# Row sums of a softmax by four accumulating ScalarE copies in place of one VectorE reduction

### What is the reference?

```python
xn = layernorm(x)                                  # (1, 2048, 256)
k, q, v = (einsum('ihd,bpd->biph', W, xn) for W in (W_K, W_Q, W_V))
scores = einsum('biph,biqh->biqp', k, q)           # causal mask, scale 1/sqrt(128)
attn = softmax(masked / sqrt(128), axis=-1)        # the row sums are its denominator
z = einsum('biqp,biph->biqh', attn, v)
s = einsum('df,bqf->bqd', W_O, z_flat)
g = silu(base(xn) + routed_lora(xn))               # 8 experts, rank 16
out = x + s * g
```

### What was edited?

ScalarE makes the row sums: for each quarter of the transposed `colsum` it copies 128 columns of the PSUM bank onto themselves and accumulates them into one column of `sums`. VectorE waits for all four and takes the reciprocal, which also frees the auxiliary bank. The three order strings were searched anew, so all jobs around these moved too.

```diff
+                elif isinstance(job, Sums):          # ScalarE
+                    act.wait_ge(aux_full, job.aux + 1)
+                    for q in range(TB):
+                        src = aux[job.aux % AUX_BANKS][:, q * P:(q + 1) * P]
+                        nc.scalar.activation(src, src, ACT.Copy,
+                                             accum_out=sums[:, job.gi % 2, q:q + 1]).then_inc(sums_ready, 1)
...
                 elif isinstance(job, Sums):          # VectorE
-                    dve.wait_ge(aux_full, job.aux + 1)
-                    nc.vector.reduce_sum(sums[:, job.gi % 2, :],
-                                         aux[job.aux % AUX_BANKS].rearrange("p (t n) -> p t n", t=TB), axis=AX)\
-                      .then_inc(aux_free, 1)
-                    dve.wait_ge(aux_free, job.aux + 1)
-                    nc.vector.reciprocal(rinv[:, job.gi % 2, :], sums[:, job.gi % 2, :]).then_inc(rinv_ready, 1)
+                    dve.wait_ge(sums_ready, TB * (job.gi + 1))
+                    nc.vector.reciprocal(rinv[:, job.gi % 2, :], sums[:, job.gi % 2, :]).then_inc(aux_free, 1)
+                    rinv_freed = job.aux + 1
                 elif isinstance(job, Out):
                     dve.wait_ge(aux_full, job.aux + 1)
                     if job.half == 0:
-                        dve.wait_ge(rinv_ready, job.gi + 1)
+                        dve.wait_ge(aux_free, rinv_freed)
...
 SCHEDULE = (
-    "w V00 Pk02 V10 w M0202 Pk03 M0212 w z7 V01 s7 | Pq03 | o70 o71 | v M0222 | M0311 v | v M0232 | S0 v M0313 "
+    "w Pk03 Pk02 V10 w M0202 Pq03 M0212 w z7 V01 s7 | V00 | o70 o71 | M0222 v | v | M0313 v M0232 | M0302 v M0311 "
...
```

More of the change, by code:

```diff
@@ L101 @@
 SCHEDULE = (
[10 rows of a table removed]
[10 rows of a table added]
 )
 START = (
-    "m0 n0 m1 n1 N00 N10 m2 Pk00 N01 Pq00 N11 M0020 M0000 M0010 M0030 n2 Pq01 m3 M0110 n3 N02 V01 Pk01 M0130 "
-    "M0111 M0100 M0101 M0120 M0131 "
+    "m0 m1 n0 n1 N00 N10 m2 Pk00 N01 Pq00 N11 M0020 M0000 M0010 n2 M0030 Pq01 m3 n3 M0130 V00 V01 N02 Pk01 M0111 "
+    "M0101 M0131 M0100 M0121 M0110 "
 )
 FIRST = (
[10 rows of a table removed]
[10 rows of a table added]
 )
@@ L280, in attention_layer @@
         sum_done = sem("sum_done")
-        rinv_ready = sem("rinv_ready")
+        sums_ready = sem("sums_ready")
         z_full = sem("z_full")
@@ L693, in _ @@
             finals = 0
-            waiting = []
+            waiting, rinv_freed = [], 0
             for job in plan:
```

### Where does the old version spend its time?

The page is one execution under the profiler, slowest core; times in us unless marked ns, Lnnn a source line. Parts: engine busy times, 40 slices in busy tenths (PEclk is TensorE's granted clock), DMA queues, the critical chain, the costliest instruction groups (busy, mean ns, idle before and its releaser), DMA issues.

```text
span 1387.4 us, 23197 instructions
## 1 busy us (share of the span) xinstructions
PE 1355.0 (98%) x7340; PEld 1156.6 (83%) x7340; DVE 1254.3 (90%) x2636; ACT 1100.5 (79%) x2459; POOL 892.7 (64%) x765
## 2 busy tenths in 40 slices
PE   5999999999999999999999999999999999999997
PEld 3788888888788888888888887988888888888987
DVE  6789998999899998989989999899989999889988
ACT  2688887888788897788877888788878889778675
POOL 5456784567566674666745777556766658476566
PEclk9999999999999999999999999999999999999999
DMA  3100001010100101100010000100011000010103
GB/s 99 32 16 16 16 9 46 9 17 16 31 24 9 24 8 32 31 17 8 17 39 17 16 16 8 47 9 17 15 32 24 16 17 9 23 36 16 24 9 107
DMA packets 30137, 33.74 MB, mean 24 GB/s; under 512 B 11072, under 2 KB 17728, under 8 KB 30016
## 3 DMA queue, kind: packets, MB, share of 16 engines
q1 hardware_dynamic: 30016, 32.26, 9.7%
HBM read 30.02 MB, written 2.23 MB: 23 GB/s over the span
## 4 chain that ended last, share of the span: by engine, by line
PE 81%; DVE 13%; ACT 3%; issue 2%; POOL 1%; DMA 0%; ACTq 0%; DVEq 0%
PE ps L327 25%; PE ps L329 24%; PE ps L328 24%; PE ps L841 7%; DVE p_lo L662 5%; DVE partmax L709 3%; PE ps L898 2%; DVE acc L751 1%; DVE z_lo L731 1%; ACT p_hi L604 1%; POOL acc L484 1%; DVE sums L735 1%; ACT ps L574 0%; ACT z_hi L609 0%; ACT probs L603 0%
## 5 line engine op out<-in xcount | busy, mean ns | idle before, releaser
L514 POOL TENSOR_TENSOR colsum<-colsum,probs 128x512 f32<-128x512 f32 (+3 forms) x512 | 640.0, 1250 | 207.9 <-ACT probs L603 176.1
L662 DVE TENSOR_TENSOR p_lo<-probs,p_hi 128x512 fp32r<-128x512 f32 (+3 forms) x640 | 576.3, 905 | 12.8 <-ACT p_hi L604 11.6
L603 ACT ACTIVATE probs<-ps 128x512 f32<-128x512 f32 (+3 forms) x640 | 345.6, 540 | 179.7 <-PE ps L329 174.8
L604 ACT ACTIVATE p_hi<-ps 128x512 fp32r<-128x512 f32 (+3 forms) x640 | 346.3, 541 | 0.0
L574 ACT ACTIVATE ps<-maxrow 128x512 f32<-128x512 f32 (+3 forms) x576 | 315.3, 547 | 0.0
L709 DVE TENSOR_REDUCE partmax<-ps 128x1 f32<-128x512 f32 x384 | 255.5, 679 | 2.7 <-PE ps L841 2.5
L327 PE MATMUL ps<-p_hi,v_hi 128*128 128x512 f32 (+3 forms) x640 | 238.0, 372 | 5.0 <-DVE p_lo L662 3.8
L327 PE MATMUL ps<-qT_hi,kT_hi 128*128 128x512 f32 (+3 forms) x640 | 237.8, 371 | 0.0
L329 PE MATMUL ps<-qT_hi,kT_lo 128*128 128x512 f32 (+3 forms) x640 | 233.0, 364 | 0.0
L328 PE MATMUL ps<-qT_lo,kT_hi 128*128 128x512 f32 (+3 forms) x640 | 232.9, 364 | 0.0
L328 PE MATMUL ps<-p_lo,v_hi 128*128 128x512 f32 (+3 forms) x640 | 232.8, 364 | 0.0
(11 more groups left out here) (115 smaller groups left out, 2337.2 us busy)
## 6 DMA issues: line engine op xcount, KB each, us to landing
spread<-max_dram SPq DMA_DIRECT2D x64, 256.0 KB, 3.9
wraw<-wqk_dram SPq DMA_DIRECT2D x16, 256.0 KB, 3.6
acc<-x_dram SPq DMA_DIRECT2D x4, 512.0 KB, 6.3
wraw<-wv_dram SPq DMA_DIRECT2D x8, 256.0 KB, 5.1
wraw<-wo_dram SPq DMA_DIRECT2D x8, 256.0 KB, 3.1
out_dram<-acc SPq DMA_DIRECT2D x8, 256.0 KB, 2.4
max_dram<-rowmax SPq DMA_DIRECT2D x64, 2.0 KB, 1.4
maxrow<-x_dram SPq DMA_DIRECT2D x2, 512.0 KB, 3.8
```

Source lines behind the costliest of these rows:

```text
L514: nc.gpsimd.tensor_tensor(total[:, c0:], total[:, c0:], tile[:, c0:], ALU.add)\
L603: nc.scalar.activation(probs[:, k, c0:], src, ACT.Exp, scale=SCALE).then_inc(probs_ready, 1)
L604: nc.scalar.activation(p_hi[:, k, c0:], src, ACT.Exp, scale=SCALE).then_inc(hi_ready, 1)
L662: nc.vector.tensor_tensor(p_lo[:, k, c0:], probs[:, k, c0:], f32(p_hi[:, k, c0:]), ALU.subtract)\
```

### What were the times without the change?

| | before |
|---|---|
| median of 3 executions | 1389.03 us (1389.02 to 1389.19) |
| the profiled execution | 1389.27 us, span 1387.4 us |
| TensorE matmuls busy | 1355.0 us, 98% |
| VectorE busy | 1254.3 us, 90% |
| ScalarE busy | 1100.5 us, 79% |
| GpSimd busy | 892.7 us, 64% |
| chain that ended last | PE 81%, DVE 13%, ACT 3% |

### What happened to the run time?

Run time stayed within half a per cent, down by 0.4%.

| | before | after |
|---|---|---|
| median | 1389.18 us (6 runs) | 1384.18 us (6 runs, 1382.76 to 1385.12) |
| ratio, 95% interval | | 0.996 (0.9949 to 0.997) |
| profiled execution | 1389.27 us, span 1387.4 us | 1382.76 us, span 1381.0 us |

A forecast was written before the change was run, and what follows sets the result against it. The prediction took TensorE to bound the kernel, busy 1264.01 of 1270.00 us from 60 to 1330 us. Its sum was 1389.0 + 3 (new gaps) - 1 (regained stalls) - 0.5 (end) = 1390.5 us, range 1385 to 1400 us.

The forecast's parts named there:

- 3 us of new gaps, less 1 us regained: TensorE: guessed 3 us of new gaps from lost order, less 1 us regained from stalls behind VectorE.
- at most 6.0 us could come back, and a little more in the first matmuls of a group: TensorE, 60 to 1330 us: only 6.0 us visible idle recoverable; first matmuls 405 ns against 392 for a third might hide more.
- The loads: Stretch from 60 to 1330 us: VectorE falls from 1164 us by about 40, ScalarE rises from 1036 by about 67.
- VectorE's wait for ScalarE: VectorE waits for four copies queued behind two exponentials and a seed: 0.8 us each, 50 us.
- it eats the 43.5 us saved: VectorE: the estimated 50 us of waiting cancels the 43.5 us saved by removing 64 reductions of 679 ns.
- The way to the other side: VectorE causes most remaining gaps, new orders place bursts in ScalarE's idle time: 3.5 us go, 1385.5 us; faster chance 0.25.
- The end of the kernel: At the end, the reduction's 0.61 us leaves VectorE's chain, as ScalarE is idle there: minus 0.5 us.

### Why was the prediction wrong?

The kernel was forecast at 1390.5 us, in a range from 1385 to 1400 us, likeliest a small loss; it took 1384.2 us, a gain of 5 us. The main cause of the gain is that the change as a whole, ScalarE's row sums together with the orders searched for them, puts VectorE's subtractions (`p_lo`), GpSimd's additions and the releases of PSUM banks so against each other that TensorE is held up less in the six middle head pairs of 80 score tiles each: 978.7 us against 986.3. A hold-up is a place where the next matmul starts late. The waits of TensorE's weight loads in these pairs add up to 25.2 us before and 13.2 after. Neither half does it: with the new orders alone the kernel took 1394.2 us (middle pairs 986.9 us), with ScalarE's sums alone 1426.7 us (1010.8 us).

- **The step that failed: "3 us of new gaps, less 1 us regained".** The size of the new gaps was a guess, priced as if the orders were given. They depend on the order far more than on the work: the same move of the sums to ScalarE costs 37 us in the old orders and saves 10 us in the new (1394.2 to 1384.2). In place of 2 us more, the six middle pairs are 7.6 us shorter. The first and the last pair, the start and the end together are 1.1 us longer.
- **That at most 6.0 us could come back, and a little more in the first matmuls of a group, was the wrong bound.** The 6.0 us were TensorE's visible idle time from 60 to 1330 us. It rose to 6.8 us, and the first matmuls of a value group went from 405 to 407 ns. What fell is the time counted as busy: 6.2 of the 6.4 us between the two profiled executions, for the same 7340 matmuls. A hold-up lies partly inside the busy time: where a weight load waited 0.75 us for VectorE, the matmul came 0.49 us late and only 0.32 us of it counted as idle. The Trainium skill, "Perfetto Trace Analysis", section "Identifying the Most-Contended Engine", says that the busy share of matmuls is a poor measure of how near a kernel is to its limit, since pipelined matmuls look smaller in a trace, and to go by the arithmetic done against the peak and by the busy share of the weight loads instead. The trace agrees on the first: matmul busy stayed at 98% over a gain of 5 us. The busy share of the weight loads barely moved, from 83% to 84%; their waits in the six middle pairs, 25.2 us and then 13.2, showed the gain.
- **The loads were right.** ScalarE was to rise by 67 us to 1103 in the stretch from 60 to 1330 us; it rose by 67.5 to 1103.4. The accumulator reads, 216 ns each, cost little since they overlap the copies: the four copies of a group with their reads take 1.1 us, the 1.14 us that the forecast had for the copies alone. VectorE was to fall by 40 us and fell by 51.7: besides the reduction it lost some time in the `p_lo` subtractions, whose total in the six middle pairs fell from 436.2 to 418.2 us. That total is not what sets the time: it was 418.9 us with ScalarE's sums in the old orders, the kernel that lost 37 us.
- **VectorE's wait for ScalarE was near in size and wrong in effect.** It was put at 50 us and is 40.3 us, in 41 of 64 groups. In the old orders it is indeed the larger part of the loss: with like copies kept on ScalarE and the wait for them taken away, that kernel went from 1426.7 to 1399.6 us. In the new orders the same edit made the kernel 6.5 us slower, 1390.7 us. That "it eats the 43.5 us saved" counted VectorE's time, which was not what ended the tiles; with the row sums left out of the old orders, all 43.5 us spared, only 2.9 us came back.
- **The way to the other side was near in its time, partly by luck, and right in part in its mechanism.** It said 1385.5 us, 1.3 us above the measured time, by gaps of VectorE that go and bursts that fall into ScalarE's idle time. The hold-ups went, but not by the spared time alone: with the row sums left out of the old orders all five hold-ups at the end of a middle pair stayed. And the bursts did not simply fall into idle time: the kernel needs VectorE's wait for them. The chance of a gain over 0.2% was put at 0.25. It deserved more, since the orders had been searched anew for the new load and the forecast's sum had no term for that.
- **The end of the kernel.** The reduction was to leave VectorE's last chain, for 0.5 us. It left it, and from the last score tile to the end took 15.3 us against 17.6, but by the new order: with the new orders and VectorE's reduction still there the end took 15.6 us, and in the old orders with the row sums left out it stayed at 17.6 us. The last pair gave it back, 179.1 against 175.7 us; it took 179.9 us with the new orders alone.

The mechanism under the hold-ups is that one instruction varies in length. VectorE's subtraction of 128x512 takes 0.68 us by itself and up to 1.8 us where an addition of GpSimd is already running as it starts, and GpSimd's 128x512 split takes 1.04 us by itself and 1.49 us beside the subtraction. In the kernel before, 238 subtractions started into such an addition with at least 0.25 us of it still to run, after the change 214. This was followed to TensorE's hold-ups at two places of the fourth pair; that it makes the whole gain is argued from these and not shown. The Trainium skill, "SBUF — State Buffer", section "Who interferes with whom", says that a VectorE instruction with two SBUF inputs contends with a GpSimd instruction that reads SBUF. The trace agrees: both operands of `p_lo` lie in SBUF, and `z_lo`, which reads one of its two from PSUM, took 0.66 to 0.69 us in all 64 instances of both traces, of which 39 and 46 had a GpSimd instruction beside them for more than 0.3 us.

Not settled: how much a search of the orders for VectorE's sums would find. With only the end of the middle pairs taken from the new orders that kernel took 1387.7 us, against 1390.5 for the kernel before beside it, and its middle pairs 984.2 us against 986.3, so 2 to 3 of the 5 us were to be had without moving any work; whether the rest was, was not tried. Nor was VectorE's reduction in the old order kept in the first and the last pair, with the change in the middle ones alone. In every kernel with the new strings the first pair took 170.4 to 171.1 us and the last 178.4 to 180.3 us, and with ScalarE's sums in the old strings 171.7 and 181.9 us, against 168.0 and 175.7 before.

### What carries over to other kernels?

Where engines run in strict program order and TensorE is near full, an engine change and the order of the jobs are one change: measure the four combinations before crediting either. The order can outweigh the work moved: here the same move lost 37 us in one order and gained 10 in the other. Judge what can come back by start-to-start distances or by the waits of the weight loads, not by idle time. And where a schedule repeats, line up one repeat of each trace and read its few hold-ups one by one; here nine of them, six before and three after, are 1.1 of the 1.6 us between the two.

### What did the runs show of the hardware that was not expected?

- Taking a wait or work away can cost time: the new orders took 1384.2 us with ScalarE's row sums, 1387.8 us with none, and 1390.7 us with like copies on ScalarE but no wait for them.
- A ScalarE copy of 128 columns with accumulator output is two instructions, 292 ns and 216 ns, and four such pairs take 1.1 us together, 0.28 us a pair.
- Which of two instructions starts first decides what a collision of VectorE and GpSimd costs. VectorE's subtraction of 128x512 took 0.66 to 0.69 us where GpSimd's addition came after it, and up to 1.8 us where the addition was already running. Where the collision falls then decides whether TensorE sees it.
